# Row 0 of B for a state-space scan: spread by a TensorE product instead of a way through memory, with three scan inputs ahead of tile 1's scaling

### What is the reference?

```python
bc = xa @ bc_w + bc_b
Bm, Cm = (bc[..., :N], bc[..., N:])                       # N = 16 states
dt = jnp.clip(jax.nn.softplus(...), 0.001, 0.1)
a_bar = jnp.exp(dt[..., None] * -(jnp.arange(N) + 1.0))
dt_mean = dt.mean(axis=2, keepdims=True)[..., None]
bx = dt_mean * Bm[:, :, None, :] * xa[..., None]          # the scan's inputs
def step(h, ts):
    a_t, bx_t, c_t = ts
    h = a_t * h + bx_t
    return (h, jnp.einsum('bdn,bn->bd', h, c_t))
```

### What was edited?

A new product of TensorE, `ssm_first_row`, comes after `turn_qk(0, 0)`. It multiplies a column of the identity, repeated 128 times, with the 32 rows of `rates_in`, so that row 0 of B stands in every partition of a bank; ScalarE copies the bank to `brow` buffer 0 after `turned_qk(0, 0)`. The decays of row 0, which are written to the same bank among others, wait for that copy in place of the mean. The store of the 16 rows stays; the loads into `brow` begin with row 1. GpSimd makes three scan inputs ahead of tile 1's scaling and one behind it, where it was two and two.

```diff
-    out += [(("dt", c), "act") for c in range(IC)] + [(("z", f), "act") for f in range(2, IC)] + [(("mean",), "dve")]
+    out += [(("dt", c), "act") for c in range(IC)] + [(("z", f), "act") for f in range(2, IC)]
+    out += [(("mean",), "dve"), (("brow",), "act")]
...
                     sp.wait_ge(b_stored, 16)
-                    for n in range(4):
+                    for n in range(1, 4):
                         load_row(sp, n)
...
+        def ssm_first_row():
+            MB.emptied(pe, ("mean",))
+            bank = MB.claim(pe, ("brow",))
+            close(mm(bank, ident[0:32, NS:NS + 1].to_broadcast([32, P]), rates_in[0:32, :], True, True), MB)
...
         ssm_mean()
         turn_qk(0, 0)
+        ssm_first_row()
...
                     act.wait_ge(dt_ready, IC)
-                    MB.emptied(act, ("mean",))
+                    MB.emptied(act, ("brow",))
...
         turned_qk(0, 0)
+        free(run(brow[:, 0, :], MB.filled(act, ("brow",)), ACT.Copy), MB)
...
-            pool.wait_ge(b_loaded[n % 2], 16 * (n // 2 + 1))
+            if n:
+                pool.wait_ge(b_loaded[n % 2], 16 * (n // 2 + n % 2))
+            else:
+                MB.emptied(pool, ("brow",))
...
-                for i in range(SLOTS // 2):
+                for i in range(SLOTS - 1):
                     inputs(i)
             if g + 1 < TILES:
                 scale_qk(*ATT[g + 1])
             if g == 0:
-                for i in range(SLOTS // 2, SLOTS):
-                    inputs(i)
+                inputs(SLOTS - 1)
```

### Where does the old version spend its time?

How to read it: one execution, slowest core, us unless ns; L and a number is a source line. 1 busy time by engine, 2 the same in 40 slices (tenths; PEclk the granted TensorE clock), 3 DMA queues, 4 the chain that set the end, 5 groups by cost and what they waited for, 6 DMA issues and landing times.

```text
span 418.8 us, 6461 instructions; the slowest of 8 cores (415.9 to 418.8 us)
## 1 busy us (share of the span) xinstructions
PE 390.6 (93%) x2314; PEld 260.0 (62%) x2314; DVE 290.7 (69%) x493; ACT 260.3 (62%) x594; POOL 239.3 (57%) x133
## 2 busy tenths in 40 slices
PE   8979878899999889999998899999999998999997
PEld 3533454559677576867777786445444446787776
DVE  4664699999999999999998696801573026743631
ACT  1778757779787887968887785433373443614311
POOL 0283499894998999899899883400321014250420
PEclk9998989999999999999999989999999999999999
DMA  7710206360245811100637543000000000000000
GB/s 226 186 50 1 56 25 182 83 188 28 81 73 144 227 32 39 27 12 27 186 91 226 167 130 95 1 0 2 0 1 0 0 2 2 2 11 3 14 2 25
DMA packets 17118, 27.69 MB, mean 66 GB/s; under 512 B 1903, under 2 KB 11950, under 8 KB 17086
## 3 DMA queue, kind: packets, MB, share of 16 engines
q1 hardware_dynamic: 17086, 27.27, 23.4%
HBM read 25.66 MB, written 0.56 MB: 63 GB/s over the span
## 4 chain that ended last, share of the span: by engine, by line
PE 61%; DVE 23%; ACT 7%; issue 6%; DMA 1%; POOL 1%; SPq 0%; DVEq 0%; ACTq 0%
PE ps L1816 34%; PE ps L613 24%; DVE one_st L1264 8%; DVE one_st L1174 5%; DVE one_y L1214 2%; PE ps L737 2%; ACT L250 2%; DVE one_hid L1434 2%; DMA one_xs<-one_xf 1%; ACT one_scratch L891 1%; ACT one_in_w L891 1%; PE ps L1824 1%; DVE one_xf L1174 1%; PE ps L622 1%; DVE two_osq L2081 1%
## 5 line engine op out<-in xcount | busy, mean ns | idle before, releaser
L1521 POOL TENSOR_TENSOR one_st<-one_brow,one_xa 128x1024 f32<-128x1024 f32 x32 | 75.4, 2361 | 9.7 <-DMA one_brow<-rows_b 6.0
L1264 DVE TENSOR_TENSOR_SCAN one_st<-ps,one_st 128x512 f32<-128x512 f32 x64 | 74.5, 1206 | 0.0
L1536 POOL TENSOR_TENSOR one_y<-one_y,one_st 128x1024 f32<-128x1024 f32 x29 | 68.5, 2365 | 1.1 <-DVE one_st L1174 1.1
L613 PE MATMUL ps<-one_wqkv,one_hT 128*128 128x512 f32 x96 | 47.3, 618 | 2.0 <-ACT one_sm L891 2.0
L891 ACT ACTIVATE ps<-one_dt 128x512 f32<-128x512 f32 x64 | 37.3, 601 | 13.3 <-DVE one_st L1264 13.2
L613 PEld LDWEIGHTS ps<-one_hid,one_w 128*128 128x128 f32 (+1 forms) x352 | 41.5, 195 | 5.7 <-ACT one_hid L891 4.1
L613 PE MATMUL ps<-one_hid,one_w 128*128 128x128 f32 (+1 forms) x352 | 42.5, 282 | 1.9 <-ACT one_hid L891 1.6
L250 ACT ACT_TABLE_LOAD x26 | 33.4, 1283 | 5.0 <-PE ps L1816 3.9
L1174 DVE TENSOR_TENSOR one_st<-one_st,ps 128x1024 f32<-128x1024 f32 x29 | 35.3, 1217 | 0.4
L891 ACT ACTIVATE one_sm<-ps,one_nmax 128x256 f32<-128x256 f32 (+1 forms) x64 | 27.6, 457 | 10.0 <-DVE one_nmax L1340 10.0
L2237 POOL TENSOR_TENSOR two_ogg<-two_og,two_gate 128x512 f32<-128x512 f32 x8 | 11.9, 1490 | 37.9 <-DVE two_og L2081 37.9
(11 more groups left out here) (226 smaller groups left out, 840.6 us busy)
## 6 DMA issues: line engine op xcount, KB each, us to landing
one_brow<-rows_b SPq DMA_DIRECT2D x16, 256.0 KB, 4.8
one_wqkv<-in_L_ffn_wqkv SPq DMA_DIRECT2D x2, 1536.0 KB, 9.9
one_w<-in_ffn_w SPq DMA_DIRECT2D x2, 1364.0 KB
one_in_w<-in_L_attn_in_w SPq DMA_DIRECT2D x1, 1024.0 KB, 7.5
one_wo<-in_L_ffn_wo SPq DMA_DIRECT2D x2, 512.0 KB, 4.6
one_w<-in_L_ffn_w SPq DMA_DIRECT2D x2, 512.0 KB
two_wq<-in_L_attn_Wq SPq DMA_DIRECT2D x1, 1024.0 KB, 6.6
two_w1t<-in_W_turned SPq DMA_DIRECT2D x1, 1024.0 KB, 8.2
```

The lines of the kernel that those rows point to most:

```text
L613: return pe.matmul(out, lhsT, rhs, start=first, stop=last)
L1264: nc.vector.tensor_tensor_scan(s, decay[:, i % 2, :], s, 0.0, ALU.mult, ALU.add).then_inc(scanned, 1)
L1521: nc.gpsimd.tensor_tensor(st[:, slot:slot + 2, :], row, xa[:, 2 * half:2 * half + 2, :], ALU.mult)\
L1536: nc.gpsimd.tensor_tensor(rows, rows, st[:, slot:slot + 2, :], ALU.add).then_inc(y_added, 1)
```

### How long did it take before?

| | before |
|---|---|
| median of 3 runs | 420.45 us (420.27 to 420.5) |
| profiled execution: time / span of the slowest core (4) | 420.61 / 418.8 us |
| spans of the eight cores | 415.9 to 418.8 us |
| busy: PE / DVE / ACT / POOL | 93% / 69% / 62% / 57% |
| chain that ended last: PE / DVE / ACT / issue / DMA / POOL | 61% / 23% / 7% / 6% / 1% / 1% |
| `inputs`, POOL, 32 of 2361 ns | 75.4 us busy, 9.7 us idle before them, 6.0 of it for a transfer into `brow` |
| `sums`, POOL, 29 of 2365 ns | 68.5 us busy, 1.1 us idle before them |

### What did the forecast say?

The prediction took the chain through TensorE and ScalarE to bound the first attention tile; removing GpSimd's wait gained nothing, product and copy added 0.4 us. 420.45 + 0.4 gives 420.85; it predicted 420.8 us, between 419.8 and 421.6.

### Faster or slower?

Slower: a run takes 1.6% more time than it did.

| | before | after |
|---|---|---|
| median of 6 runs each, side by side | 420.37 us | 427.01 us |
| ratio, 95% interval | | 1.0157 (1.0128 to 1.0186) |
| profiled execution: time / span of the slowest core | 420.61 / 418.8 us (core 4) | 427.42 / 425.6 us (core 1) |
| spans of the eight cores | 415.9 to 418.8 us | 419.6 to 425.6 us |

The kernel became slower by 1.6%; 420.8 us had been forecast, with 421.6 as the upper end.

What follows compares the result with a forecast made beforehand.

Steps and rivals of the forecast that it cites:

- The product and the copy stand in the chain and add 0.4 us: First attention tile: the product, about 1.0 us, holds the scores up by 0.2; with copy and decays, exponentials come 0.4 later.
- Tile 1's scaling doesn't move forward, and GpSimd's lead is lost while it waits for VectorE: Tile 1's scaling still waits for VectorE's rotation; GpSimd's 2.4 us lead is lost in its 4.50 us idle before 98.43.
- GpSimd is beside this chain: First attention tile: GpSimd stands outside the TensorE and ScalarE chain; removing its 5.99 us wait starts nothing there earlier.
- the sum: +0.4 us on the exponentials, the projection behind them and all that follows, with no transfer wait to take it back.

### Why was the prediction wrong?

**Main cause, shown.** With row 0 in place early, GpSimd starts its scan inputs about 3 us earlier, into a time in which VectorE splits the C rows into bf16 parts by a cast, a copy and a subtraction between tensors in SBUF. These three make no headway until GpSimd's current instruction ends: together they take 5.65 us in place of 1.38 on the slowest core. With the three moved ahead of tile 0's row maxima, so that they are nearly over when GpSimd's first input begins, and all else of the change kept, the kernel took 1.0008 times the time of before (0.9992 to 1.0024) in place of 1.0157; with GpSimd held back until they had ended, and two inputs ahead of the scaling, it took 420.4 and 420.9 us; and two unused products of GpSimd, added to the kernel before in GpSimd's idle time with nothing of the change, made it 1.0103 times as long (1.0041 to 1.0165). The Trainium skill, "SBUF — State Buffer", section "Who interferes with whom", states that GpSimd's port pair is also VectorE's second one and is held for a whole instruction, that copies and casts contend for it in their two-port modes, and that a `tensor_tensor` with two SBUF inputs contends with GpSimd's reads. The traces agree with that rule: the cast goes from 0.42 to 0.58 us, the copy from 0.28 to 2.33 and the subtraction from 0.68 to 2.74, while the row maxima, with one input in PSUM, stay at 1.65 us.

**"The product and the copy stand in the chain and add 0.4 us": right.** From the mean's last product to the exponentials it is 0.50 us more. With product and copy kept and GpSimd held back until VectorE's split was over, the stretch from VectorE's first cast behind the mean to the first scan is 10.96 us against 10.49 before the change, means over eight cores: 0.47.

**"Tile 1's scaling doesn't move forward, and GpSimd's lead is lost while it waits for VectorE": right as far as it goes.** GpSimd stood idle for 4.65 us in front of tile 1's scaling and for 4.53 us in front of the one two tiles on. But the scaling didn't stay where it was either: counted from the first cast it came 3.4 us later, since the rotation that it waits for was itself late. Without the hold-up, three inputs ahead of the scaling (the split moved) were no faster than two (GpSimd held back): 420.4 to 421.4 against 420.4 and 420.9 us.

**"GpSimd is beside this chain", so that its move costs nothing: this step failed.** GpSimd is beside the chain by its semaphores, but not by its way to memory. The forecast took the durations of VectorE's instructions as fixed while it moved 7 us of GpSimd work over them. The spans of the eight cores grew by 5.9 us on average. Of these, 3.1 lie between the first cast and the first scan: 0.5 of them are the product and the copy, the rest is the hold-up of 4.3 us, less the slack that VectorE had behind it (1.4 us against the kernel with GpSimd held back, on cores of the same kind). Another 0.8 lie ahead of all that was changed, where the cores of one execution differ by up to 5 us in these traces.

**What lies behind the stall, the clock with it, wasn't in the sum.** TensorE idled for 3.78 us behind the late VectorE (0.63 at that point before) and for 2.32 us later, and on seven of eight cores it ran at the lower of its two levels once more between 66 and 78 us. The stretch from the first scan to stage two grew by 2.0 us on average, from 200.5 to 202.5; on the one core without the second fall it is 200.8 us, on the others 201.7 to 203.6. That these 2.0 us are the clock isn't shown, and single cores of the kernel before speak against the clock alone (201.0 us on two without a fall up to 90 us, 199.3 to 199.4 on three with one). Shown is that they vanish with the hold-up: 200.1 to 200.5 us.

**The two parts of the edit work together.** With the early row 0 but only two inputs ahead, the copy (and the cast a little) is held up, 2.2 us in all, of which 0.9 arrive at the first scan; one run took 421.6 us. The third input meets the subtraction as well; then 2.9 of 4.3 us arrive. The order alone, without the early row 0, has no time to compare, so this rests on one time and on the traces.

**What the page and trace of before gave away.** GpSimd and VectorE had touched there already: on core 4 GpSimd's first two inputs began at 48.88 while the subtraction (48.46 to 49.14) still ran, and took 4.82 us; on core 0, clear of it, they took 4.68. And the first addition of GpSimd, beside a `tensor_tensor` of VectorE with both inputs in SBUF, took 2.81 us where the same form later takes 2.36; that the two belong together there wasn't tested. From the kernel before, core 4:

```profile
38.02 0.68 DVE L1174 TENSOR_TENSOR one_turned<-one_dt 128x512 f32<-128x512 f32 x1
38.09 2.81 POOL L1506 TENSOR_TENSOR one_qk<-one_qk,one_scratch 128x1024 f32<-128x1024 f32 x1 [7.79 <-DVE one_scratch L1174]
```

A row with an unusual duration for its form could have been the warning.

### What carries over to other kernels?

When GpSimd work is moved forward, list VectorE's instructions in the time that it moves into, and mark those that copy or cast within SBUF or read two tensors from SBUF: each can be held up for nearly a whole GpSimd instruction (here by 2.0 to 2.1 us, beside GpSimd instructions of 2.4). Idle time of an engine off the chain is sometimes what lets the engine on the chain run. Such a hold-up doesn't show as idle time in the profile, but as a longer instruction; compare durations of the same form, not only waits.

### What did the runs show of the hardware?

- When GpSimd's instructions follow each other without a gap, VectorE gets in between them for one instruction only: cast, copy and subtraction ended at 49.54, 51.91 and 54.66 us, behind three consecutive ends of GpSimd's.
- GpSimd loses little in turn: three inputs took 7.20 us while they held VectorE up and 6.98 elsewhere, against 4.3 us on VectorE. Where VectorE's subtraction had begun first, it kept its 0.68 us and GpSimd's three inputs took 7.46.
- A `tensor_tensor` of 32 x 512 elements with both inputs in SBUF went from 0.68 to 2.72 us beside GpSimd; the row maxima, with their input in PSUM, stayed at 1.65 beside the same GpSimd work.
- The stall of 4.3 us on VectorE came with a second fall of TensorE's clock on seven of eight cores, between 66 and 78 us; the same projection took 3.75 us at the lower level and 1.90 at the higher one.
